# Engine loop unrolled, first loads reordered, and a weight's rounding split between two engines

## What was changed

Three things. All engines' streams are written out over all batches, with no hardware loop. At the start the context is loaded into a tile of its own (a part of `scores`) right behind x, is transposed first, and its and x's first low parts are made by VectorE where GpSimd did it; TensorE then projects k ahead of q; three more weight chunks are split ahead of the first slot. The rounding of the feed-forward kernel, one quarter a slot, is divided: GpSimd scales a quarter (slots 0 to 3 of batch 1), VectorE makes its grid in the next slot, and GpSimd adds and subtracts it.

```diff
         def iterations(eng, body, end, before_loop=None):
-            for it in range(PEELED):
-                body(it, it % 2)
-            if before_loop:
-                before_loop()
-            with eng.Fori(PEELED // 2, (BATCH - 2) // 2) as pair:
-                for parity in range(2):
-                    body(2 * pair + parity, parity)
-            for it in range(BATCH - 2, end):
+            for it in range(end):
+                if it == PEELED and before_loop:
+                    before_loop()
                 body(it, it % 2)
...
             if static(it) and it == 0:
-                first = FIRST_CHUNKS + 2 * (p + 1 if p else 0)
-                return range(first, min(first + (2 if p else 4), len(W_CHUNKS)))
+                first = FIRST_CHUNKS + 2 * (p + 1)
+                return range(first, min(first + 2, len(W_CHUNKS))) if p else range(STAGES, first + 2)
...
             sp.dma_start(x_in[:], rows(x, 0)).then_inc(x_loaded, 16)
+            sp.dma_start(first_ctx, rows(ctx, 0)).then_inc(c_loaded, 16)
             for n in range(FIRST_CHUNKS):
                 load_chunk(n)
...
-            sp.wait_ge(g_full, TT)
-            sp.dma_start(x_in[:], rows(ctx, 0)).then_inc(c_loaded, 16)
...
             pe.wait_ge(consts_done, N_CONSTS)
+            pe.wait_ge(c_loaded, 16)
+            for t in range(TT):
+                turn_in(ps_g[t % 2], t, first_ctx)
             for t in range(TT):
                 pe.wait_ge(normed_x, t + 1)
-                turn_in(ps_g[t % 2], t)
-            pe.wait_ge(c_loaded, 16)
-            for t in range(TT):
                 pe.wait_ge(g_free, t + 1)
                 turn_in(ps_g[t % 2], t)
             pe.wait_ge(g_free, 2 * TT - 1)
-            pe.wait_ge(x_split, 1)
-            pe.wait_ge(w_split, 1)
-            project(ps_g[0], "q", xt_hi, xt_lo, 0)
             pe.wait_ge(c_split, 1)
             pe.wait_ge(w_split, 2)
-            project(ps_g[0], "k", ct_hi, ct_lo, 0, T).then_inc(g_full, 1)
+            project(ps_g[0], "k", ct_hi, ct_lo, 0, T)
+            pe.wait_ge(x_split, 1)
+            project(ps_g[0], "q", xt_hi, xt_lo, 0).then_inc(g_full, 1)
...
-            def round_kernel(c):
-
-                if c == 0:
-                    dve.wait_ge(kern_loaded, 16)
-                q, g = quot[:, 0, :], quot[:, 1, :]
-                kern16 = grid[:].bitcast(BF16).rearrange("p t e -> p (t e)")
-                n = step(nc.vector.tensor_scalar(q, kern16[:, c * E:(c + 1) * E], scale_inv[:, 1:2], None, ALU.mult))
-                dve.wait_ge(vec_steps, n)
-                n = step(to_grid(g, q))
-                dve.wait_ge(vec_steps, n)
-                n = step(nc.vector.tensor_tensor(q, q, g, ALU.add))
-                dve.wait_ge(vec_steps, n)
-                n = step(nc.vector.tensor_tensor(w_ffn[:, c, :], q, g, ALU.subtract))
-                dve.wait_ge(vec_steps, n)
+            def kernel_grid(c):
+
+                dve.wait_ge(kern_scaled, c + 1)
+                to_grid(quot[:, 1, :], quot[:, 0, :]).then_inc(kern_grid, 1)
...
+            dve.wait_ge(c_high, 1)
+            nc.vector.tensor_tensor(ct_lo[:], ct[:], ct_hi[:].bitcast(F32), ALU.subtract).then_inc(c_split, 1)
             low_chunks(range(FIRST_CHUNKS))
+            dve.wait_ge(x_high, 1)
+            nc.vector.tensor_tensor(xt_lo[:], xt[:], xt_hi[:].bitcast(F32), ALU.subtract).then_inc(x_split, 1)
+            low_chunks(range(FIRST_CHUNKS, FIRST_CHUNKS + 2))
...
+            low_chunks(range(FIRST_CHUNKS + 2, STAGES))
...
-            pool.wait_ge(x_high, 1)
-            low_x()
-            pool.wait_ge(c_high, 1)
-            low_c()
...
+            def scale_kernel(c):
+
+                if c == 0:
+                    pool.wait_ge(kern_loaded, 16)
+                kern16 = grid[:].bitcast(BF16).rearrange("p t e -> p (t e)")
+                scaled(quot[:, 0, :], kern16[:, c * E:(c + 1) * E], scale_inv[:, 1:2]).then_inc(kern_scaled, 1)
+
+            def round_kernel(c):
+
+                pool.wait_ge(kern_grid, c + 1)
+                n = step(nc.gpsimd.tensor_tensor(quot[:, 0, :], quot[:, 0, :], quot[:, 1, :], ALU.add))
+                pool.wait_ge(pool_steps, n)
+                ins = nc.gpsimd.tensor_tensor(w_ffn[:, c, :], quot[:, 0, :], quot[:, 1, :], ALU.subtract)
+                if c == EC - 1:
+                    ins.then_inc(scales_done, 1)
+                else:
+                    pool.wait_ge(pool_steps, step(ins))
...
+                    if it == 1 and 1 <= p <= EC:
+                        round_kernel(p - 1)
+                    if it == 1 and p < EC:
+                        scale_kernel(p)
```

More of the change, by code:

```diff
@@ L222, in program @@
         w_high, w_split = sem("w_high"), sem("w_split")
+        kern_scaled, kern_grid = sem("kern_scaled"), sem("kern_grid")
         x_loaded, c_loaded, res_loaded, stored = sem("x_loaded"), sem("c_loaded"), sem("res_loaded"), sem("stored")
@@ L253, in program @@
         STAGES = len(stage)
+        first_ctx = scores[:, 0:TT * E].rearrange("p (t e) -> p t e", t=TT)
         def by_chunk(t):
@@ L325, in _ @@
                 sp.dma_start(dst, src.partition_broadcast(P)).then_inc(small_loaded, 16)
-            sp.wait_ge(g_full, TT)
-            sp.dma_start(x_in[:], rows(ctx, 0)).then_inc(c_loaded, 16)
             for n in range(FIRST_CHUNKS, STAGES):
                 load_chunk(n)
+            load_w_out_raw(0)
+            load_w_out_raw(1)
             sp.wait_ge(g_full, 2 * TT)
             sp.dma_start(x_in[:], rows(x, 1)).then_inc(x_loaded, 16)
-            load_w_out_raw(0)
-            load_w_out_raw(1)
             for n in range(STAGES, len(W_CHUNKS)):
@@ L411, in project_v, with turn_in @@
                 last.then_inc(g_full, 1)
-            def turn_in(bank, t):
+            def turn_in(bank, t, src=x_in):
                 for c in range(EC):
-                    last = nc.tensor.transpose(bank[:, c * P:(c + 1) * P], x_in[:, t, c:E:EC], ident[:])
+                    last = nc.tensor.transpose(bank[:, c * P:(c + 1) * P], src[:, t, c:E:EC], ident[:])
                 last.then_inc(g_full, 1)
@@ L714, in first_tokens @@
                 high_part(hi, dst, done)
+            first_tokens(0, ct, ct_hi, c_high)
             high_chunks(range(FIRST_CHUNKS))
-            first_tokens(0, xt, xt_hi, x_high)
-            first_tokens(TT, ct, ct_hi, c_high)
+            first_tokens(TT, xt, xt_hi, x_high)
             act.wait_ge(small_loaded, 16 * 6)
             nc.scalar.activation(gate_t[:], gates[:], ACT.Tanh).then_inc(gates_done, 1)
+            high_chunks(range(FIRST_CHUNKS, FIRST_CHUNKS + 2))
             act.wait_ge(consts_done, N_CONSTS)
@@ L723, in _ @@
             copy_to(qk_pair[:, 0, :])(ps_g[0][:])
+            high_chunks(range(FIRST_CHUNKS + 2, STAGES))
             act.wait_ge(g_full, 2 * TT + 2)
@@ L763, in body @@
                 for p in range(PAIRS):
-                    high_chunks(slot_chunks(it, p))
                     if has_unit(it, p - 4):
@@ L770, in body @@
                         copy_scores(it, p)
+                    high_chunks(slot_chunks(it, p))
                     if has_unit(it, p - 1):
@@ L914, in body @@
                     low_chunks(slot_chunks(it, p))
+                    if it == 1 and 1 <= p <= EC:
+                        kernel_grid(p - 1)
                     if p == 0 and has_batch(it, 1):
@@ L936, in body @@
                         inverse(it, p, 1)
[L937 to L940, removed]
                 if has_batch(it, -2):
@@ L1085, in x2_factors, with quotient @@
                 ln_factors(1)
-            def quotient(parity, t):
+            def quotient(it, parity, t):
+                if it == 1:
+                    pool.wait_ge(scales_done, 3)
                 n = step(normalise(normed[:, t, :], res[:, 1 - parity, t, :], 1, t))
@@ L1109, in while_exponentials @@
                 if p == 5 and has_batch(it, -1):
-                    quotient(parity, 1)
+                    quotient(it, parity, 1)
                 if p == 7 and has_batch(it, -2):
@@ L1123, in after_unit @@
                 if p == 4 and has_batch(it, -1):
-                    quotient(parity, 0)
+                    quotient(it, parity, 0)
             def body(it, parity):
```

## The computation

```python
# 16 heads of 64, float32
q = einsum('bte,hed->bhtd', layernorm(x), Wq); k = einsum('bse,hed->bhsd', ctx, Wk); v = einsum('bse,hed->bhsd', ctx, Wv)
scores = where(causal, q @ k.T * 64 ** -0.5, -inf)
thresh = top_k(scores, 25)[0][..., -1:]           # a tenth of 256 keys
att = softmax(where(scores >= thresh, scores, -inf))
x = x + tanh(g_xattn) * ((att @ v) @ W_proj + b_proj)
x2 = layernorm(x).astype(bfloat16)
x_q, k_q = float8_e4m3(x2 / s_in), float8_e4m3(kernel / s_k)
x = x + tanh(g_ffn) * ((x_q @ k_q * (s_in * s_k)).astype(bfloat16) + bias)
```

## Where the time went without the edit

| | before |
|---|---|
| median of 3 runs | 2336.14 us (2335.99 to 2336.3) |
| the profiled execution | 2336.31 us, span 2334.5 us |
| mean granted clock of TensorE | 0.984 of full speed |
| TensorE busy | 2226.7 us, 95% of the span |
| VectorE busy | 1981.8 us, 85% |
| GpSimd busy | 1744.3 us, 75% |
| ScalarE busy | 1670.4 us, 72% |
| chain that ended last | TensorE 83%, ScalarE 6%, VectorE 4%, issue 3%, GpSimd 2% |

### One profiled run, no edit

One profiled execution on the slowest core, in us unless ns is written; L12 is line 12 of the kernel. 1 busy time (PEld: TensorE's weight loads), 2 busy tenths in 40 slices (PEclk: granted clock), 3 DMA queues, 4 the chain that ended last, 5 costly groups with the idle time before them and its releaser, 6 DMA issues.

```text
span 2334.5 us, 73563 instructions
## 1 busy us (share of the span) xinstructions
PE 2226.7 (95%) x23552; PEld 1905.8 (82%) x23552; DVE 1981.8 (85%) x10282; ACT 1670.4 (72%) x5174; POOL 1744.3 (75%) x2642
## 2 busy tenths in 40 slices
PE   6989999999999999999999999999999999999994
PEld 5868888888888888888888888888888888888872
DVE  5997888889888888888889888888888889888883
ACT  4766777777777776777777777776777777777772
POOL 4666778877777877777877777877777777778765
PEclk9999999999999999999999999999999999999996
DMA  4322222232223232223232222222223233222222
GB/s 151 105 87 74 91 93 93 82 101 94 91 92 95 81 100 93 92 92 101 75 101 95 89 92 100 79 97 97 90 91 101 76 99 99 86 92 101 74 82 73
DMA packets 80981, 215.89 MB, mean 92 GB/s; under 512 B 7088, under 2 KB 13872, under 8 KB 80560
## 3 DMA queue, kind: packets, MB, share of 16 engines
q10 hardware_dynamic: 35712, 130.04, 16.8%
q1 hardware_dynamic: 44848, 80.62, 10.2%
HBM read 189.66 MB, written 20.97 MB: 90 GB/s over the span
## 4 chain that ended last, share of the span: by engine, by line
PE 83%; ACT 6%; DVE 4%; issue 3%; POOL 2%; ACTq 0%; DMA 0%; another core or an unknown queue 0%; POOLq 0%; DVEq 0%
PE ps_g L384 32%; PE ps_g L409 14%; PE ps_y L521 14%; PE ps_x L500 6%; PE ps_s L460 6%; PE ps_t L474 4%; PE ps_g L417 3%; PE ps_g L539 3%; ACT prob L659 2%; PE ps_x L481 2%; DVE rest L845 1%; DVE top L837 1%; ACT ffn_in L610 1%; ACT v_half L610 1%; PE ps_s L444 1%
## 5 line engine op out<-in xcount | busy, mean ns | idle before, releaser
L969 POOL TENSOR_SCALAR prob<-prob,row_inv 128x256 f32<-128x256 f32 (+7 forms) x1024 | 432.6, 441 | 502.8 <-DVE row_inv L821 502.8
L837 DVE MAX8 top<-rest 128x8 f32<-128x256 f32 (+6 forms) x2688 | 689.3, 312 | 0.0
L845 DVE MATCH_REPLACE8 rest<-top,rest 128x256 f32<-128x256 f32 (+6 forms) x1792 | 535.1, 310 | 0.0
L659 ACT ACTIVATE prob<-prob,max_bias 128x256 f32<-128x256 f32 (+7 forms) x1024 | 414.3, 414 | 78.7 <-POOL prob L1014 78.6
L1014 POOL TENSOR_TENSOR prob<-scores,prob 128x288 f32<-128x288 f32 (+2 forms) x512 | 431.1, 863 | 3.2 <-ACT prob L648 1.0
L521 PE MATMUL ps_y<-w_out,head_hi 128*128 128x512 f32 x1024 | 391.1, 423 | 38.1 <-issue 26.3
L837 DVE MAX8 top<-scores 128x8 f32<-128x256 f32 (+7 forms) x1024 | 242.2, 298 | 145.9 <-ACT scores L636 140.4
L648 ACT ACTIVATE prob<-scores,thr_bias 128x256 f32<-128x256 f32 (+7 forms) x1024 | 347.3, 433 | 22.9 <-DVE thr_bias L851 22.9
L384 PE MATMUL ps_g<-xt_hi,wq_hi 128*128 128x256 f32 x1024 | 314.0, 307 | 2.7 <-DVE wk_lo L881 2.7
L384 PE MATMUL ps_g<-ct_hi,wk_hi 128*128 128x256 f32 x1024 | 290.6, 284 | 1.4 <-POOL ct_lo L988 1.4
L384 PE MATMUL ps_g<-ct_hi,wk_lo 128*128 128x256 f32 x1024 | 290.6, 284 | 0.0
(11 more groups left out here) (112 smaller groups left out, 5670.4 us busy)
## 6 DMA issues: line engine op xcount, KB each, us to landing
w_out<-w_out_kept ACTq DMA_DIRECT2D x248, 512.0 KB, 3.3
x_in<-in_x SPq DMA_DIRECT2D x32, 512.0 KB, 3.5
x_in<-in_ctx SPq DMA_DIRECT2D x32, 512.0 KB, 4.6
res<-in_x SPq DMA_DIRECT2D x32, 512.0 KB, 3.6
out<-res SPq DMA_DIRECT2D x32, 512.0 KB, 2.8
w_out_kept<-w_out SPq DMA_DIRECT2D x8, 512.0 KB, 3.5
ffn_in<-in_L_xattn_W_proj SPq DMA_DIRECT2D x8, 256.0 KB, 4.1
res<-in_L_xattn_Wq SPq DMA_DIRECT2D x3, 512.0 KB, 5.5
```

Of the source, the lines that this page charges most:

```text
L659: nc.scalar.activation(at, at, ACT.Exp, bias=max_bias[:, b, n:n + 1], scale=SCALE, accum_out=row_sum[:, b, n:n + 1]).then_inc(exp_done, 1)
L837: found[j] = step(nc.vector.max(top[:, b, n, 8 * r:8 * r + 8], found_in(r, j)))
L845: found[j] = step(nc.vector.match_replace(rest[:, R_AT[j]:R_AT[j] + WIDTH[j]], top[:, b, n, 8 * r:8 * r + 8], found_in(r, j), REMOVED))
L969: return nc.gpsimd.tensor_scalar(out_, in_, a, b, ALU.mult, ALU.mult)
```

## Forecast, written ahead of the run

TensorE was taken to bound the middle of the run, with a chain ending mostly in VectorE before about 183 us. Terms 26 + 6 + 8 = 40 us took 2336 to 2296 us, range 2281 to 2307.

## On the chip

Faster: a run takes 1.5% less time than it did.

| | before | after |
|---|---|---|
| median | 2336.06 us (4 runs, 2333.46 to 2336.3) | 2300.37 us (4 runs, 2300.0 to 2300.52) |
| ratio | | 0.9849, 95% interval 0.9832 to 0.9867 |
| span of the profiled execution | 2334.5 us | 2298.7 us |
| mean granted clock | 0.984 | 0.984 |
| TensorE busy | 2226.7 us | 2210.8 us |

A forecast was written before the change was run, and what follows sets the result against it.

The forecast's parts named there:

- 26 us for the loop: Mid-run, TensorE: without the loop, 13 issue waits of 2.0 us ahead of the first output projection go, 26 us.
- 6 for the start: Before about 183 us: context load under x's layer norm and low parts moved to VectorE give about 6 us.
- 8 for the rounding: Feed-forward kernel's rounding, four slots: scaling, addition and subtraction leave VectorE, 1.94 us each, 8 us; GpSimd may give part back.
- TensorE's busy time is untouched: Whole kernel: the change leaves TensorE's busy time as it was; no size of its own in the sum.
- later stages pass an earlier start on in full: Behind the start: TensorE is bound by work there, so time won at the start reaches the end in full.
- straight code brings no waits of its own: Stretch 200 to 220 us before, taken as loop-free: TensorE busy 20.00 of 20.00, so straight code costs no waits.
- the other way: Rival, 28 straight batches: fresh fetching costs 2.3 us each, 64 us back against 40, 2360 us; slower was given 0.03.

## Review

### Why the time came close to the forecast, and why two of the three steps were off

The forecast was 2296 us (2281 to 2307) and the time 2300.4 us, but its three terms were not what they were taken to be. Forecast: 26 us for the loop, 6 for the start, 8 for the rounding. Measured by adding one part after the other: 38.3 us for the loop taken away, 6.9 us more with the new start, and minus 9.8 us with the shared rounding. (That they add up to the whole is so by construction and proves nothing: each is the difference from the kernel measured ahead of it. What a part would be worth in another order was not measured.) The sum came near the forecast of 40 because two errors, of +12 and of -18 us, mostly cancelled: that is luck.

**The main cause of the gain is the loop taken away**: with that alone the kernel took 2297.4 us against 2335.7, 38.3 us less. The mechanism was forecast rightly, that each turn back makes TensorE, which sets the pace there, wait about 2 us for nothing that the profile shows (a wait named issue), and that straight code has no such waits. With four batches a turn instead of two, 6 waits were left of 13 and the time fell by 18.5 us.

**The size of that term was too small, because only the waits were counted.** The step took 13 waits of 2.0 us and said that TensorE's busy time is untouched. Whole intervals show what that leaves out. From batch to batch, 10 of the 13 intervals across a turn were 70.9 us on average and three were 72.5 (each is the time from VectorE's addition in one batch to that in the next), against 68.7 inside a turn and 68.5 with no loop. That makes 13 times 2.2, 29 us; three times 1.6, 5 us; and 28 batches times 0.2 (0.18 unrounded), 5 us: about 39 where the trace shows 38.1. The 1.6 us of three turns goes with TensorE's clock: over the 6 us around these three waits the granted clock was 0.72, around the other ten 1.00. Windows of the kernel before around two turns (stretch, length, busy us of PE, PEld, DVE, ACT and POOL, granted clock, DMA share, GB/s):

```profile
744.00:750.00 6.00, 3.88 (x56) 2.98 (x61) 5.93 (x31) 2.96 (x12) 3.64 (x4) 1.00 0.28 81
...
1163.00:1169.00 6.00, 3.90 (x19) 2.67 (x19) 5.83 (x30) 2.63 (x11) 3.64 (x4) 0.72 0.27 93
```

and the chain of waits of the kernel before at the same two turns:

```profile
744.42 2.12 issue
746.55 1.64 PE ps_y L521 x6
...
1163.32 2.10 issue
1165.43 2.92 PE ps_y L521 x6
```

The wait is as long in both (2.12 and 2.10 us), but behind the second the granted clock is 0.72 over the 6 us, so part of them was spent at 1.2 GHz instead of 2.4, and the same six matmuls take 2.92 us instead of 1.64. A wait of TensorE can thus cost more than its length, and a list of waits doesn't show it. Even the 1.64 us are more than the 1.40 us that the same six took at that place without the loop. Where the 0.2 us inside a turn goes was not isolated; the loop's body has instructions that compute addresses and waits, which straight code has not, and that is argued only. With four batches a turn it was still there, at 68.7 us a batch.

The Trainium skill, Runtime: NRT & Kernel Launch, section Instruction fetch mechanics, states that instructions are prefetched in sequence and that a taken branch out of the present window must fetch its target first, and gives this as one reason why kernels prefer full unrolling where possible. The traces agree: one wait of about 2.0 us at each turn back, none in 28 straight batches. They don't show what the engine waits for.

**The start was forecast about right.** Loading the context behind x, in a tile of its own, and making the first low parts on VectorE was put at 6 us; 6.9 us were measured as the difference between two kernels that differ in the whole new start alone (2297.4 and 2290.5 us). TensorE has done its first 48 projection matmuls at 21.0 us in the one with the new start and at 27.9 in the other. What the load, the low parts, the order of k and q and the three weight chunks gave each was not measured. The step that later stages pass an earlier start on in full was too simple: at VectorE's addition of the attention's output these two kernels are 7.7 us apart in batch 1 (141.06 and 148.75 us) and 6.4 us in batch 2, and what VectorE's rounding alone gains on the shared one falls from 13.1 to 10.7 us at the same two places, to 9.8 us in the measured time.

**The rounding was forecast with the wrong sign.** The step was: scaling, addition and subtraction leave VectorE, 1.94 us in each of four slots, so 8 us are gained, perhaps a part given back by GpSimd. Measured: the shared rounding costs 9.8 us against the same kernel with the rounding on VectorE alone (2300.4 and 2290.5 us). What failed was to price the work that moves and not the hand-off. VectorE's list has its part at the head of a slot, ahead of the thresholds, and in the trace no threshold begins until it is done (the grid at 120.80 us, the first max at 124.69). GpSimd scales a quarter at the very end of its slot, behind normalising (1.46 us) and rounding the quarter before (1.26 and 1.28 us); and normalising itself waits for a reciprocal that VectorE makes at the end of its thresholds. So the two engines took turns, VectorE stood idle for up to 5.0 us at a time, 17.2 us over four slots, and a slot took 15.1 us on average where it had taken 10.9. Moving VectorE's part behind its slot's thresholds, with no other change, brought 2281.0 us, 19.4 us less than the change as made. That settles that the place of one instruction pair in VectorE's order made a gain into a loss: sharing the work was worthwhile, and 9.6 us better than leaving it on VectorE. How much of the 19.4 us was the idle time and how much that the pair itself ran slower at the old place (below) was not measured apart.

**That straight code brings no waits of its own came out, but the reading behind it was wrong.** It was read from the kernel before, where TensorE is busy for 20.00 of 20.00 us from 200 to 220 us, taken for a stretch with no loop. The loop begins with batch 2, and the statistics in that batch's slot 0 stand at 183.31 us in the trace before:

```profile
183.31 1.29 DVE L857 BATCH_NORM_STATS2 bn<-x_in 128x6 f32<-128x512 f32 x2 [0.25 <-DVE top L837]
```

So that stretch lies inside the loop's first turn, and it could say nothing against the other way, in which each of 28 straight batches meets a wait of 2.3 us and the time is 2360 us. What speaks against that is the kernel with the loop alone taken away: no issue wait is left ahead of its output projection, and batches came every 68.5 us.

### What to carry to other kernels

On the engine that sets the pace, a turn of a hardware loop cost 2.6 us here, more than its visible wait, because the work behind the wait is slower too; compare whole intervals from batch to batch, across a turn and inside one, rather than waits. When work is shared between two engines that each take their list in order, write down for each hand-off what stands ahead of it on both sides: a consumer's part goes where its producer has long finished, behind the consumer's own long work and not ahead of it. And time the parts of a change singly even when the whole fits the forecast: here the whole fitted while one part was off by 18 us, and a better order of the same instructions was worth another 19 us.

### What the runs showed of the hardware that was not expected

- A wait of 2.0 to 2.2 us on TensorE was followed by a lower granted clock at three of 13 turns and not at the other ten (waits of 1.8 to 2.3 us), with the same work around it; it cost 1.6 us each time.
- VectorE has the wait of the loop's turn as well: 29.2 us over 13, ahead of its statistics (183 to 2100 us of the kernel before), and none there without the loop. What it alone adds to the time was not measured.
- VectorE's two passes that make the rounding grid (a mask of the exponent, then a maximum and a multiplication) ran much slower beside GpSimd. At the head of the slot, where GpSimd begins another operation at about the same moment, they took 1476 and 1089 ns (medians of four); with the same instructions behind the thresholds, 420 and 578 ns. In return GpSimd's four row scalings, which start there about 0.2 us behind the first pass, took 1.67 to 2.18 us instead of 1.46 (in the kernel before, beside VectorE's whole rounding, 2.35 to 2.44). The passes in the kernel after, and then with VectorE's part moved behind the thresholds, from the list of instructions on the tile quot:

```profile
L868 DVE TENSOR_SCALAR quot<-quot x4: 426/1476/1489, 107.1 to 151.6; 128x512 int32<-128x512 int32 x4
L870 DVE TENSOR_SCALAR quot<-quot x4: 809/1089/1123, 107.5 to 153.1; 128x512 f32<-128x512 f32 x4
```
```profile
L868 DVE TENSOR_SCALAR quot<-quot x4: 417/420/422, 113.3 to 143.7; 128x512 int32<-128x512 int32 x4
L870 DVE TENSOR_SCALAR quot<-quot x4: 566/578/592, 113.8 to 144.1; 128x512 f32<-128x512 f32 x4
```

  (columns: shortest, median and longest ns; first and last start.) In three slots that is about 1.6 us a slot beside the idle 5. The Trainium skill, SBUF — State Buffer, section SBUF: two separate sides, states that VectorE and GpSimd share one pair of ports as an exclusive lock, held for a whole instruction by whichever starts first, where VectorE's instruction runs in a two-port mode or has two inputs in SBUF. Three of the four first passes agree in kind: they began 0.07 us behind a GpSimd instruction of 1.26 or 1.27 us and took about 1.06 us longer (1476 against 420 ns). The remaining one, the first in time, doesn't: it began 0.05 us behind GpSimd's normalising of x (107.07 and 107.02 us) and took 426 ns. No run isolated it, so what slows the passes stays open.
